# Own places in each engine's order for every piece, and outputs finished within the expert stage, in a two-layer recurrent and expert network

## What was changed

First, the ticks. Before, most engines placed what they do with a piece at a fixed distance from TensorE's tick for it (`TICK[name] + 1`). Now a table WHEN holds a place for each piece on each of the other engines, and PLAN's own ticks are new too; SyncE, which had a fixed order per turn, is woven in the same way. With the ticks the order of the pieces in the three side banks changes. Second, the tail. `gated` and the tail are gone. In an expert step GpSimd gathers the rows of `kept_x` and `kept_s` that belong to the step's slots, VectorE multiplies and adds, and GpSimd scatters the finished rows to `out`; empty slots get an index beyond the bound and are dropped. The plain rows are loaded with their x1, s and indices and scattered likewise. The token's number travels in a spare column of its row.

```diff
 PLAN = [
-    (ENDING, {"a1_0": 9, "a1_1": 9, "o1_0": 11, "o1_1": 14}),
-    (GLOBAL, {"a0_0": 41, "a0_1": 41, "o0_0": 43, "o0_1": 45}),
-    (BETWEEN, {"yT0": 0, "yT1": 0, "p1_0": 3, "p1_1": 4, "p1_2": 6, "p1_3": 7, "k1": 22,
-               "q1_0": 24, "q1_1": 25, "q1_2": 27, "q1_3": 28}),
-    (GATE, {"ffn0": 10, "ffn1": 12}),
-    (BACK, {"zT0": 21, "zT1": 21, "logit": 23, "count": 27}),
-    (RECUR, {"u0_0": 27, "u0_1": 27, "u1_0": 37, "u1_1": 37, "out0": 50, "out1": 52}),
-    (FRONT, {"xT0": 16, "xT1": 16, "p0_0": 20, "p0_1": 22, "p0_2": 24, "p0_3": 29, "had0": 31, "had1": 33,
-             "k0": 42, "q0_0": 44, "q0_1": 46, "q0_2": 48, "q0_3": 49, "qT": 39}),
+    (ENDING, {"a1_0": 9, "a1_1": 6, "o1_0": 11, "o1_1": 14}),
+    (GLOBAL, {"a0_0": 42, "a0_1": 40, "o0_0": 43, "o0_1": 45}),
+    (BETWEEN, {"yT0": 0, "yT1": 4, "p1_0": 2, "p1_1": 5, "p1_2": 8, "p1_3": 10, "k1": 23, "q1_0": 24, "q1_1": 26, "q1_2": 26, "q1_3": 28}),
+    (GATE, {"ffn0": 10, "ffn1": 13}),
+    (BACK, {"zT0": 22, "zT1": 21, "logit": 23, "count": 24}),
+    (RECUR, {"u0_0": 24, "u0_1": 24, "u1_0": 37, "u1_1": 36, "out0": 51, "out1": 57}),
+    (FRONT, {"xT0": 11, "xT1": 12, "p0_0": 20, "p0_1": 22, "p0_2": 25, "p0_3": 30, "had0": 30, "had1": 30, "k0": 46, "q0_0": 49, "q0_1": 49, "q0_2": 49, "q0_3": 52, "qT": 39}),
 ]
 TICK = {n: t for _, names in PLAN for n, t in names.items()}
-TAKEN = {"had0": 36, "had1": 36}
+WHEN = {
+    "stats": 2, "normed": 9, "rstd": 5, "r1": 11, "xT0": 13, "xT1": 11, "p0_0": 20, "p0_1": 23, "p0_2": 26, "p0_3": 28,
+    "p1_0": 4, "p1_1": 5, "p1_2": 8, "p1_3": 11, "square0": 32, "square1": 11, "rope_half0": 31, "rope_half1": 11, "sums0": 36, "sums1": 13,
+    "turned0": 36, "turned1": 15, "rn0": 35, "rn1": 16, "scaled0": 37, "scaled1": 17, "hi0": 38, "hi1": 19, "low0": 42, "low1": 21,
+    "had0": 34, "had1": 34, "round": 36, "qT": 40, "k0": 47, "q0_0": 49, "q0_1": 49, "q0_2": 49, "q0_3": 55, "k1": 24,
+    "q1_0": 25, "q1_1": 27, "q1_2": 27, "q1_3": 27, "ffn0": 10, "ffn1": 13, "gate_exp": 15, "gate_cap": 19, "gate_ln": 23, "gate": 24,
+    "squares": 1, "yT0": 1, "yT1": 6, "a0_0": 42, "o0_0": 44, "o0_1": 46, "a1_0": 7, "o1_0": 12, "o1_1": 15, "x1": 16,
+    "rstd2": 16, "xn2": 19, "zT0": 23, "zT1": 22, "skip": 24, "logit": 24, "logit_exp": 24, "count": 25, "scatter": 27, "u0_0": 25,
+    "u0_sum": 28, "u0_scan": 33, "u0_turn": 33, "u0_hid": 34, "u1_0": 38, "u1_sum": 43, "u1_scan": 45, "u1_turn": 45, "u1_hid": 48, "out0": 54,
+    "out1": 56, "load_x": 3, "store_x1": 13, "load_x1": 16, "store_idx": 32, "store_s": 55, "r0": 18, "r1_": 23, "r2": 32, "r3": 7,
+    "O3": 4, "t3": 6,
+}
...
-            def prepare_qk(s, kind, chain, tick):
-
-                yield tick
+            def prepare_qk(s, kind, chain):
+
+                yield WHEN[f"sums{kind}"]
...
             def expert(e, b):
...
                     if j < PLAIN_STEPS:
                         if came(d, 2):
-                            sp.wait_ge(plain_stored.sems[j % 2], plain_stored.at(d - 2, j % 2))
-                        sp.dma_start(plain[j % 2][:, :, :], plain_rows(slots, d)).then_inc(plain_loaded.sems[j % 2], 16)
-                    if came(n, 2):
-                        store_rows(n - 2, nb)
-                    if j:
-                        store_plain(d - 1, 1 - j % 2)
...
+                            sp.wait_ge(plain_scattered.sems[j % 2], plain_scattered.at(d - 2, j % 2))
+                        alone(sp)
+                        for dst, src in ((plain[j % 2][:, :, :], plain_rows(slots, d)), (plain_x1[j % 2][:, :, :], rows(kept_x, d)),
+                                         (plain_s[j % 2][:, :, :], rows(kept_s, d)),
+                                         (idx[j % 2][:, :], kept_idx[bass.ds(d * P, P), :])):
+                            sp.dma_start(dst, src).then_inc(plain_loaded.sems[j % 2], 16)
...
-            def gather(s, b):
-                pool.wait_ge(end_loaded.sems[b], end_loaded.at(s, b))
-                if came(s, DEEP):
-                    pool.wait_ge(out_stored.sems[b], out_stored.at(s - DEEP, b))
+            def scatter(rows_, to, done):
                 alone(pool)
                 for t in range(T):
                     pool.indirect_dma_start(
-                        end_g[b][:, t, :], None, gated[:, :],
-                        bass.IndirectOffsetOnAxis(ap=idx[b][:, t:t + 1], axis=0)).then_inc(end_gathered.sems[b], 16)
-            sequences(pool, gather)
+                        out[:, :], bass.IndirectOffsetOnAxis(ap=to[:, t:t + 1], axis=0), rows_[:, t, :], None,
+                        bounds_check=NTOK - 1, oob_is_err=False).then_inc(done, 16)
...
+            def expert(e, b):
+                for j in range(STEPS):
+                    n, nb, d = e * STEPS + j, (b * STEPS + j) % 2, e * PLAIN_STEPS + j
+                    pool.wait_ge(slot_index.sem, slot_index.at(n))
+                    if came(n, 2):
+                        pool.wait_ge(slot_final.sem, slot_final.at(n - 2))
+                    alone(pool)
+                    for dst, src in ((slot_x1[nb], kept_x), (slot_s[nb], kept_s)):
+                        for t in range(T):
+                            pool.indirect_dma_start(
+                                dst[:, t, :], None, src[:, :],
+                                bass.IndirectOffsetOnAxis(ap=slot_from[j][:, t:t + 1], axis=0)).then_inc(slot_gathered.sems[nb], 16)
+                    if came(n):
+                        scatter_slot(n - 1, 1 - nb, (j - 1) % STEPS)
+                    if j < PLAIN_STEPS:
+                        scatter_plain(d, j % 2)
...
             def gate_rows(n, nb, d, db):
...
+                if slot:
+                    v.wait_ge(slot_gathered.sems[nb], slot_gathered.at(n - 1, nb))
+                    v.wait_ge(slot_gated.sem, slot_gated.at(n - 1))
+                    tt(rows_out[nb][:, :, :], rows_out[nb][:, :, :], slot_s[nb][:, :, :], ALU.mult).then_inc(slot_scaled.sem, 1)
...
+                if slot:
+                    v.wait_ge(slot_scaled.sem, slot_scaled.at(n - 1))
+                    tt(rows_out[nb][:, :, :], rows_out[nb][:, :, :], slot_x1[nb][:, :, :], ALU.add).then_inc(slot_final.sem, 1)
...
             experts(v, expert)
             gate_rows(E * STEPS, (E * STEPS - 1) % 2, None, 0)
-
-            def last_part(s, b):
-                v.wait_ge(end_loaded.sems[b], end_loaded.at(s, b))
-                v.wait_ge(end_gathered.sems[b], end_gathered.at(s, b))
-                tt(end_g[b][:, :, :], end_g[b][:, :, :], end_s[b][:, :, :], ALU.mult).then_inc(end_multiplied.sem, 1)
-                v.wait_ge(end_multiplied.sem, end_multiplied.at(s))
-                tt(end_g[b][:, :, :], end_g[b][:, :, :], end_x1[b][:, :, :], ALU.add).then_inc(out_ready.sem, 1)
-            sequences(v, last_part)
```

More of the change, by code:

```diff
@@ L49 @@
 PLAIN_STEPS = 4
-DEEP = 4
 STEPS = CAP // SLOTS
@@ L53 @@
 TWO_PI = 2.0 * np.pi
-assert E * PLAIN_STEPS == NSEQ and NSEQ % DEEP == 0
+assert E * PLAIN_STEPS == NSEQ
 assert CAP % SLOTS == 0 and KT == 2 and T == 4
@@ L326, in build_program @@
         (RSTD, M1, M2, R1, LN, RSTD2, SS2, R2, AMAX, QSC, QINV, MX, MX2, SE, PM, POS, EID, KEPT,
-         FLAT, DIFF, NK, LN2, LN3) = range(23)
+         FLAT, DIFF, NK, LN2, LN3, NOWHERE) = range(24)
         nrm = sb("nrm", [3, T * (H + KVH)])
@@ L333, in build_program @@
         tokid = sb("tokid", [T])
-        idx = [sb(f"idx{b}", [T], U32) for b in range(DEEP)]
+        idx = [sb(f"idx{b}", [T], U32) for b in range(2)]
+        plain_to = [sb(f"plain_to{b}", [T], U32) for b in range(2)]
+        slot_from = [sb(f"slot_from{j}", [T], U32) for j in range(STEPS)]
+        slot_to = [sb(f"slot_to{j}", [T], U32) for j in range(STEPS)]
         w1 = [q[:, :, :].rearrange("p h s -> p (h s)").bitcast(F32).rearrange("p (k f) -> p k f", k=KT) for q in qT]
@@ L343, in build_program @@
         rowsT = [xT, zT]
-        end_x1 = [xn[0], xn[1], x2[1], tmp[2]]
-        end_s = [s_out, gate[0], gate[1], attnT[:, :, :].rearrange("p k t -> p (k t)").rearrange("p (t d) -> p t d", t=T)]
-        end_g = [x_in, x2[0], x1, attn]
+        slot_x1, slot_s = [xn[0], xn[1]], [s_out, gate[0]]
+        plain_x1, plain_s = [x2[1], tmp[2]], [gate[1], attnT[:, :, :].rearrange("p k t -> p (k t)").rearrange("p (t d) -> p t d", t=T)]
         hidden = probs_all[:, 0:FT * SLOTS].rearrange("p (f n) -> p f n", f=FT)
@@ L416, in build_program @@
         slot_gated = signal("slot_gated", 1)
-        plain_loaded = pair("plain_loaded", 1)
+        slot_index = signal("slot_index", 1)
+        slot_gathered = pair("slot_gathered", 2 * T)
+        slot_scaled = signal("slot_scaled", 1)
+        slot_final = signal("slot_final", 1)
+        slot_scattered = pair("slot_scattered", T)
+        plain_loaded = pair("plain_loaded", 4)
         plain_exp = signal("plain_exp", 1)
@@ L422, in build_program @@
         plain_gated = signal("plain_gated", 1)
[L423 to L428, removed]
+        plain_index = signal("plain_index", 1)
```

(136 more changed lines are left out.)

117 lines of the change are left out of this document (56 added, 61 removed).

## The program it belongs to

```python
x = hidden
x = x + global_latent_attn(rmsnorm(x, norm1_w), ...)     # 16 heads of 16, causal
x = x + local_gqa_attn(rmsnorm(x, norm2_w), ...)         # window of 64
...
xh = x @ H                                               # Hadamard, then 4-bit activations, ternary weights
xq = _quantize_activations(xh)
return jnp.einsum('bsi,oi->bso', xq, wq)
...
h = diag_lambda * h + bu_t                               # complex, scanned over the 512 tokens
...
# experts: top 1 of 8, capacity int(1.25 * tokens / 8) = 2560 rows each, relu between W1 (256x1024) and W2 (1024x256)
g = _silu(_L1_ffn_ref(xn, L1_ffn_Wr, L1_ffn_W1, L1_ffn_W2))
x = x + s * g
return x
```

## Baseline

| | before |
|---|---|
| time, median of 3 (lowest, highest) | 5539.37 us (5538.62, 5540.93) |
| the profiled execution's own time | 5531.82 us |
| its span | 5530.0 us |
| mean granted TensorE clock | 0.885 |
| busy share PE, DVE, ACT, POOL | 78%, 54%, 42%, 33% |

### One profiled run, no edit

One profiled execution on the slowest core, in us unless ns is written; L12 is line 12 of the kernel. 1 busy time (PEld: TensorE's weight loads), 2 busy tenths in 40 slices (PEclk: granted clock), 3 DMA queues, 4 the chain that ended last, 5 costly groups with the idle time before them and its releaser, 6 DMA issues.

```text
span 5530.0 us, 81297 instructions
## 1 busy us (share of the span) xinstructions
PE 4300.2 (78%) x25352; PEld 2458.1 (44%) x25352; DVE 2989.3 (54%) x5283; ACT 2322.0 (42%) x5098; POOL 1843.1 (33%) x2098
## 2 busy tenths in 40 slices
PE   4878777877777887778777787777859999999950
PEld 2444434443444443444444344434435666666630
DVE  4466666666666666766556666666552222222224
ACT  3654444444545444444445454444412333333320
POOL 1344444444444444444434344444430000000026
PEclk9888888888988888988889888888979999999975
DMA  9100000000000000000000000000004222222249
GB/s 292 30 28 20 22 23 21 20 24 25 20 21 28 21 22 23 20 21 28 21 21 20 24 24 21 24 21 20 20 24 133 67 72 84 84 80 77 84 136 346
DMA packets 269887, 291.95 MB, mean 53 GB/s; under 512 B 22416, under 2 KB 259024, under 8 KB 269392
## 3 DMA queue, kind: packets, MB, share of 16 engines
q1 hardware_dynamic: 257104, 252.01, 14.6%
q0 software_dynamic: 12288, 33.83, 1.7%
HBM read 142.27 MB, written 143.52 MB: 52 GB/s over the span
## 4 chain that ended last, share of the span: by engine, by line
PE 42%; DVE 25%; issue 11%; ACT 8%; POOL 5%; DMA 2%; ACTq 0%; POOLq 0%; DVEq 0%; SPq 0%
PE work L847 13%; PE work L1081 10%; PE score L1070 8%; ACT probs_all L1166 4%; PE work L922 3%; PE score L895 3%; PE work L1070 2%; DVE tmp L1663 2%; POOL probs_all L750 2%; DVE ropetmps L1413 2%; DVE rot L1419 1%; PE work L876 1%; DVE stats L1393 1%; DVE rot L1417 1%; POOL probs_all L757 1%
## 5 line engine op out<-in xcount | busy, mean ns | idle before, releaser
L1166 ACT ACTIVATE probs_all<-score 128x384 f32<-128x384 f32 (+2 forms) x2560 | 1120.8, 504 | 1682.0 <-PE score L895 1680.3
L750 POOL TENSOR_SCALAR_AFFINE_SELECT probs_all<-probs_all 128x512 f32<-128x512 f32 x1024 | 700.8, 685 | 2177.2 <-ACT probs_all L1166 2176.1
L922 PE MATMUL work<-probs_all,v_sb 128*32 128x192 f32 (+4 forms) x8192 | 683.8, 403 | 90.4 <-POOL probs_all L757 56.4
L895 PE MATMUL score<-qT,kT 64*128 64x384 f16 (+2 forms) x2560 | 576.0, 362 | 228.5 <-ACT probs_all L1166 221.5
L1004 PE MATMUL work<-zT,bT 128*128 128x512 f32 x512 | 300.3, 729 | 287.4 <-DVE xT L1512 287.4
L895 PEld LDWEIGHTS score<-qT,kT 64*128 64x128 f16 x2560 | 155.6, 94 | 744.0 <-ACT probs_all L1166 397.6
L807 POOL DMA_INDIRECT x_in<-gated,idx x32 | 33.8, 1057 | 1215.9 <-DMA gated<-attn 1203.5
L757 POOL TENSOR_SCALAR_AFFINE_SELECT probs_all<-probs_all 128x512 f32<-128x512 f32 (+1 forms) x512 | 370.3, 723 | 66.2
L922 PEld LDWEIGHTS work<-probs_all,v_sb 128*32 128x32 f32 x8192 | 168.3, 111 | 321.8 <-issue 203.6
L1707 DVE TENSOR_SCALAR probs_all<-score 128x512 f32<-128x512 f32 x80 | 55.4, 692 | 469.0 <-PE score L1070 469.0
L1460 DVE RECIPROCAL rden<-work 128x16 f32<-128x16 f32 x256 | 64.0, 250 | 450.8 <-PE work L930 450.8
(11 more groups left out here) (244 smaller groups left out, 8061.2 us busy)
## 6 DMA issues: line engine op xcount, KB each, us to landing
slots<-zeros SPq DMA_DIRECT2D x72, 520.0 KB, 9.2
gated<-x SPq DMA_DIRECT2D x36, 512.0 KB, 3.0
x_in<-in_x SPq DMA_DIRECT2D x32, 512.0 KB, 4.1
x<-in_x SPq DMA_DIRECT2D x32, 512.0 KB, 3.8
kept_x<-x SPq DMA_DIRECT2D x32, 512.0 KB, 2.9
kept_s<-s_out SPq DMA_DIRECT2D x32, 512.0 KB, 3.1
xn<-slots SPq DMA_DIRECT2D x20, 520.0 KB, 3.8
qk<-slots SPq DMA_DIRECT2D x20, 520.0 KB, 3.9
```

The costliest lines, as they stand in the source:

```text
L750: tri = pool.affine_select(out=pr[:, :, 0:P], in_=pr[:, :, 0:P], compare_op=ALU.is_ge, fill=0.0, base=0, pattern=[[0, GH], [1, P]], channe ...
L895: mm(score[c % 3][:, 0:heads * w].rearrange("p (h w) -> p h w", h=heads), kT[kind][rows_, kb, g // 2, :], qT[kind][rows_, at:at + heads, k ...
L922: last = mm(bank(name)[32 * j:32 * j + 32, kb * P:kb * P + w], v_sb[2 if kind else b][:, kb, 2 * (g // 2) + j % 2, :], pr[:, j, :], start= ...
L1166: f(pr[:, h0:h0 + 2 * heads - 1:2, :], score[chunk % 3][:, 0:heads * w].rearrange("p (h w) -> p h w", h=heads), ACT.Exp, scale=HD ** -0.5) ...
```

## Forecast, written ahead of the run

The prediction split the span into pipeline, expert stage (bound by TensorE) and tail, each with its own limit. From 5539 us it took 178 for the tail, added 10 for the experts and took 100 for the pipeline: 5271 us, range 5150 to 5385.

## Measured

New time over old: 0.9337, so faster.

| | before | after |
|---|---|---|
| median of 4 (lowest, highest) | 5538.99 us (5535.97, 5540.93) | 5171.84 us (5170.25, 5172.81) |
| ratio, 95% interval | | 0.9337 (0.9321 to 0.9353) |
| span of the profiled execution | 5530.0 us | 5169.8 us |
| mean granted TensorE clock | 0.885 | 0.898 |

A forecast was written before the change was run, and what follows sets the result against it.

The forecast's parts named there:

- The tail: After the last expert matmul: 193 us of store, gather, multiply, add and store shrink to 15 us, giving back about 178 us.
- The expert stage: Expert steps, where TensorE sets the time: the added gathers, multiplies, adds and scatters fit beside it, costing 10 us.
- The pipeline: Attention and recurrence: the quantizer's read ahead of the rope sums gives 3 us a sequence, about 100 us.
- The way to the slower side: Pipeline: a producer placed behind work waiting for another engine costs 6 us a sequence, ending at 5563 us; slower 0.04.

## Review

### Why the prediction was right, and for half of it the reason was not

The kernel went from 5539.0 to 5171.8 us. With only the tail's work moved into the expert stage and every tick as before it took 5361.0 us, so that move gave 178 us. The new ticks gave the other 189 us, and two causes in them are isolated by runs: the early normalization of the next sequence (77 us on the old order, 72 on the new) and the quantizer's early read (114 us on the new order, nothing on the old). A "turn" below is the pipeline's work on one sequence, 125.8 us with the old ticks and 119.3 after the change.

**The tail, said to give back 178 us.** Right. After the gate on the last expert rows the kernel took 193 us before and takes 19.6 us now (two VectorE passes of 1.24 us, four scatters, their landing), where 15 were allowed; the two traces differ by 173.5 us after the last matmul. With all ticks put back and only the expert stage new, the kernel took 5361.0 us, 178 less than before.

**The expert stage, said to cost 10 us more.** It cost none: 1170.5 us before, 1170.6 after, and TensorE is busy for 1152.9 and 1152.8 us of it. GpSimd works 15.1 us of a 29 us step (16 and more forecast), VectorE's added work is about 4.7 us a step (465.3 us for 276.6 at its old share, over 40 steps; 5 to 6 forecast), and DMA stands at 0.44. Each kept below TensorE's own time.

**The pipeline, said to give back 100 us, as the least certain term.** It gave 187 us, and this is the step that failed, in size and in reason. The forecast looked at TensorE's largest wait, for the quantizer to read its two banks, took half of it as gain and took off what would return elsewhere, as VectorE is one long chain there. It left the front's early normalization out. On the old order its reasoning came out at nothing: with the quantizer's read moved ahead of the rope sums and nothing else, the wait fell from 198 to 69 us in 20 turns and the kernel took 5361.9 us against 5361.0. From the routing to the copy of the attention output VectorE works there without a gap (38.05 of 39.37 us in one turn, with the early normalization in as well), and after the wait for the quantizer TensorE waits again for other results of that list; the reorder changes which of them is late first, not when the list is through. Of the 129 us, 114 came back as three other waits of TensorE, and in all its idle time fell by 42 us, which became busy time at a lower mean granted clock (0.85 for 0.87).

**What made the 189 us of the ticks.** Two causes in them were isolated, and a part stays open. First, the front's statistics and normalization of the next sequence now stand at the start of the turn instead of in its middle, where TensorE had waited for them (27.3 us in 20 turns, gone after the move): worth 77 us with all other ticks old (5283.6 against 5361.0), and 72 us with all others new (5243.6 against 5171.8; there TensorE's transposes of these rows were put back with them). It is nearly the same on both sides and so a cause by itself. The prediction did not name it. Second, the early read is worth 114 us within the new order (5285.9 us when it alone is put back), and nothing on the old one, with or without the early normalization (5281.4 with both, 5283.6 without the read). The traces show a difference between the two orders: with the late read in the new order, VectorE is busy only 33.75 of 41.06 us of that stretch in one turn, and its copy of the attention output waits for TensorE instead of TensorE waiting for VectorE again, so what TensorE loses at the quantizer is likely lost to the turn. That reading is argued from the waits; no run isolates it. The read is then also 9.8 us later than in the changed kernel, where the move on the old order was one of 6.3 us.

Which of the new places give VectorE that room was not isolated. The new order also takes the copy of the attention output ahead of 4.7 us of other work; putting that alone back costs 59 us (5231.2). But adding that copy's and its projection's new places to the old order, with the early front and the early read, cost 42 us (5323.8 against 5281.4): it brought the copy 3.9 us sooner, and the rest of the turn took 5.3 us more. So these places are part of the new order's worth, and added alone they don't make up the rest of it; whether the early read pays beside them is open, as they were not run with the late read. The single prices don't add up either: put back one at a time, the three moves cost 72, 114 and 59 us, 245 in all, and the whole of the ticks is worth 189. An untried candidate for what holds the old order back is ScalarE: with the early read on the old order (both moves in) it stands idle 178.8 us in 20 turns before the root that waits for VectorE's sums (26.1 without the early read), and TensorE then waits 55.5 us for the copy behind it, a wait that is not on the changed kernel's list of the same window. But the new order has 130.1 us of ScalarE's wait left, in 21 turns, and gains all the same:

```profile
ACT nrm L1101 <- DVE nrm L1394: 178.8, 20, 8.9
```

```profile
ACT nrm L1101 <- DVE nrm L1394: 130.1, 21, 6.6
```

The first line is of the old order with early front and early read, the second of the changed kernel.

**The sum.** 5271 us were predicted and 5171.8 measured, inside the range of 5150 to 5385 us but near its end. Of the 99 us between them the pipeline's term makes 87 (100 forecast, 187 by the traces) and the expert stage's 10. That the early read paid was in part luck: the same move is worth nothing on the old order, and what made it pay in the new one is not in the forecast. The way to the slower side, a new order that puts a producer behind a foreign wait, did not come about as a whole; that the new places of the attention's end cost 42 us when they were added to the old order with both moves shows that a part of the new order can cost time.

### What to carry to other kernels

In this kernel TensorE's largest wait was worth its time only where the engine it waited for had slack. So look first whether the releaser is busy without a gap from one fixed point to the next, and whether TensorE waits for it again behind that wait; then look for work that can leave that stretch for a place where the engine idles. Moving the front's normalization to the start of the turn kept its value on both orders tried, while moves within the busy stretch were worth 0 or 114 us, depending on the others, so the prices of single places in this woven order don't add up. A tail of gathers, at 0.83 of the DMA engines and with TensorE at rest, went for nothing into a stage that TensorE fills to 98%; each engine's added work stayed below the step there.

### What the runs showed of the hardware

Some VectorE instructions grow by about 3 us when GpSimd's rope products (L680, two in 3.10 us) run beside them, and others don't. In the old order with the early normalization and the early read it is the recurrence's scan, in 29 of 32 sequences, elsewhere 1.21 us:

```profile
2036.20 4.52 DVE L1650 TENSOR_TENSOR_SCAN tmp<-lam,tmp 128x512 f32<-128x512 f32 x1
```

```profile
2036.53 3.10 POOL L680 TENSOR_TENSOR ropetmps<-qk,rope 128x640 f32<-128x640 f32 x2
```

A reduction over one tile (L1394) takes 1.48 us beside such a pair as well as elsewhere:

```profile
1994.15 1.48 DVE L1394 TENSOR_REDUCE nrm<-rot 128x80 f32<-128x1280 f32 x1
```

```profile
1992.72 3.10 POOL L680 TENSOR_TENSOR ropetmps<-qk,rope 128x640 f32<-128x640 f32 x2
```

In the changed kernel the scans are free of it, and the time falls on a step of the quantizer over 128x2 numbers, between its two reads, in 31 sequences, elsewhere 0.17 us:

```profile
2104.17 3.35 DVE L1496 TENSOR_SCALAR sc<-sc 128x2 f32<-128x2 f32 x1
```

```profile
2104.39 3.10 POOL L680 TENSOR_TENSOR ropetmps<-qk,rope 128x640 f32<-128x640 f32 x2
```

In both, VectorE's instruction ends close to or after the end of GpSimd's pair (2040.72 against 2039.63 us, 2107.52 against 2107.49 us): the change moved this cost onto another instruction and did not remove it. The Trainium skill, "SBUF — State Buffer", section "SBUF: two separate sides", says that the port pair which the two engines share is an exclusive lock: whoever starts first, GpSimd's instruction or one of VectorE's that is in a 2-port mode or has two SBUF inputs (this only against a GpSimd instruction that reads SBUF), keeps it for the whole instruction, and the other one blocks fully. The trace agrees in that 128x2 numbers lose as much (3.2 us) as the scan with its two inputs (3.3 us), and the reduction with one input nothing. It doesn't bear out who came first: the recorded starts of the two long VectorE instructions lie 0.33 and 0.22 us ahead of GpSimd's pair, and still they end behind it. Whether the step over 128x2 numbers was in a 2-port mode, and what the port's share in its time is, was not isolated by a run.
